# Turning half of the context on TensorE, and running the three-pass products pass by pass

**Trace summary.** The page is one execution under the profiler, slowest core; times in us unless marked ns, Lnnn a source line. Parts: engine busy times, 40 slices in busy tenths (PEclk is TensorE's granted clock), DMA queues, the critical chain, the costliest instruction groups (busy, mean ns, idle before and its releaser), DMA issues.

```text
span 106.1 us, 1059 instructions; the slowest of 8 cores (100.2 to 106.1 us)
## 1 busy us (share of the span) xinstructions
PE 86.0 (81%) x346; PEld 57.5 (54%) x346; DVE 68.1 (64%) x122; ACT 55.9 (53%) x83; POOL 18.0 (17%) x36
## 2 busy tenths in 40 slices
PE   0019659963599999999799999998629999999980
PEld 0013033410459784777576874664417858996980
DVE  0514699675777899669475929707979486907700
ACT  5005799695699437180769495309900518625000
POOL 5003200030003046000002000000062000399400
PEclk9999995899998888888888888888886688888888
DMA  0969999999999999999999999600000000000041
GB/s 1 175 213 295 332 330 358 289 309 329 319 335 292 334 295 350 338 329 321 329 300 324 329 347 323 216 22 0 0 0 6 0 0 0 0 0 0 6 148 49
DMA packets 6341, 21.08 MB, mean 199 GB/s; under 512 B 960, under 2 KB 1216, under 8 KB 6336
## 3 DMA queue, kind: packets, MB, share of 16 engines
q1 hardware_dynamic: 6336, 21.01, 62.8%
HBM read 20.48 MB, written 0.52 MB: 198 GB/s over the span
## 4 chain that ended last, share of the span: by engine, by line
PE 62%; DMA 14%; DVE 9%; SPq 5%; ACT 4%; issue 3%; DVEq 0%; ACTq 0%
PE acc_a L677 19%; DMA ctx_raw<-ctx 14%; PE acc_b L677 14%; PE aux L677 5%; PE acc_b L814 4%; SPq L202 4%; PE tp L669 4%; PE acc_b L736 4%; DVE ctx_lo L322 2%; PE aux L861 2%; PE acc_b L747 2%; PE acc_a L842 2%; PE aux L755 2%; PE acc_a L833 1%; DVE x_sb L380 1%
## 5 line engine op out<-in xcount | busy, mean ns | idle before, releaser
L569 ACT ACTIVATE y<-ctx_raw,small 128x1024 f32<-128x1024 f32 x8 | 9.9, 1235 | 7.4 <-DMA ctx_raw<-ctx 7.4
L305 DVE TENSOR_TENSOR t_lo<-tp,t_hi 128x512 fp32r<-128x512 f32 x8 | 5.5, 692 | 11.4 <-ACT t_hi L526 11.4
L317 DVE TENSOR_TENSOR ctxt_lo<-ctxt,ctxt_hi 128x1024 fp32r<-128x1024 f32 x8 | 9.7, 1222 | 2.4 <-ACT ctxt_hi L546 2.4
L328 DVE TENSOR_TENSOR w_lo<-w,w_hi 128x1024 fp32r<-128x1024 f32 x7 | 8.7, 1267 | 3.5 <-ACT w_hi L558 3.5
L526 ACT ACTIVATE t_hi<-tp 128x512 fp32r<-128x512 f32 x8 | 4.8, 599 | 11.2 <-PE tp L669 11.2
L690 PE MATMUL acc_a<-x_sb,x_unit 128*128 128x512 f32 x4 | 3.8, 1093 | 7.6 <-DMA x_sb<-x 7.6
L311 DVE TENSOR_TENSOR w_lo<-w,w_hi 128x1024 fp32r<-128x1024 f32 x6 | 9.3, 1580 | 0.2 <-ACT w_hi L540 0.2
L677 PE MATMUL acc_b<-w_hi,t_hi 128*128 128x512 f32 (+1 forms) x20 | 9.0, 449 | 0.0
L677 PE MATMUL acc_a<-ctxt_hi,t_hi 128*128 128x512 f32 x16 | 8.0, 502 | 0.7 <-DVE t_lo L305 0.7
L546 ACT ACTIVATE ctxt_hi<-ctxt 128x1024 fp32r<-128x1024 f32 x8 | 8.0, 1047 | 0.3 <-DMA ctxt<-ctx_t 0.3
L677 PE MATMUL acc_b<-w_hi,t_lo 128*128 128x512 f32 (+1 forms) x20 | 7.6, 378 | 0.0
(11 more groups left out here) (165 smaller groups left out, 194.4 us busy)
## 6 DMA issues: line engine op xcount, KB each, us to landing
w<-w_t SPq DMA_DIRECT2D x16, 512.0 KB, 15.6
ctx_raw<-ctx SPq DMA_DIRECT2D x8, 512.0 KB, 11.5
ctxt<-ctx_t SPq DMA_DIRECT2D x8, 512.0 KB, 20.1
bias<-b SPq DMA_DIRECT2D x2, 512.0 KB, 18.7
bb<-bb_t SPq DMA_DIRECT2D x2, 512.0 KB, 18.4
a<-a_t SPq DMA_DIRECT2D x1, 544.0 KB, 18.8
x_sb<-x SPq DMA_DIRECT2D x1, 512.0 KB, 6.3
a<-a_t SPq DMA_DIRECT2D x1, 512.0 KB, 17.8
```

The lines of the kernel that those rows point to most:

```text
L305: nc.vector.tensor_tensor(out=lo, in0=bank(g).rearrange("p (k r) -> p k r", k=KH), in1=hi.bitcast(F32), op=ALU.subtract).then_inc(lo_done, 1)
L317: nc.vector.tensor_tensor(out=ctxt_lo[:, h, pk(i), :], in0=ctxt[:, h, pk(i), :], in1=ctxt_hi[:, h, pk(i), :].bitcast(F32), op=ALU.subtract ...
L328: nc.vector.tensor_tensor(out=w1_lo[:, h, pk(i), :], in0=w1[:, h, pk(i), :], in1=w1_hi[:, h, pk(i), :].bitcast(F32), op=ALU.subtract).then ...
L569: nc.scalar.activation(y2[:, k % RING, :], ctx_raw[:, k, :], ACT.Identity, bias=z2_mid, scale=inv_s2, accum_out=y2_sum[:, k:k + 1]).then_i ...
```

**Starting point.**

- median of 3 runs: 105.49 us (104.89 to 109.15)
- the profiled execution, its slowest core (core 3): span 106.1 us
- spans of the 8 cores: 100.2 to 106.1 us
- mean granted TensorE clock: core 3: 0.844; cores 4 to 7: 0.949 to 0.966
- TensorE busy: 86.0 us, 81% of the span
- VectorE, ScalarE, GpSimd busy: 68.1, 55.9, 18.0 us
- moved by DMA: 21.08 MB, at about 290 to 350 GB/s from 10 to 65 us
- chain that ended last: TensorE 62%, DMA 14%, VectorE 9%, ScalarE 4%

**Computes.**

```python
def reference(x, ctx_4096, ...):
    def fake_quant(x, scale, zp):
        q = jnp.clip(jnp.round(x / s + z), 0.0, 255.0)
        return (q - z) * s
    # 1: product of the rounded rows and the rounded context
    x = x + fake_quant(_layernorm(x)) @ fake_quant(ctx_4096)
    # 2: linear, plus low-rank terms of the top 2 of 8 experts
    n = _layernorm(x)
    x = x + (n @ base_w.T + base_b + 2.0 * lora_out(n, gate_w, lora_A, lora_B))
    # 3: softmax attention on the raw context
    n = _layernorm(x)
    x = x + softmax(n @ ctx_4096.T) @ ctx_4096
    # 4: linear, plus the weighted sum of 8 low-rank terms
    n = _layernorm(x)
    x = x + (n @ W.T + bias + lora(n, lora_A, lora_B, lora_weights))
    return x
```

**Modification.** Of the transposed context, only the columns that belong to the last four context tiles are fetched (`FETCHED`, 4 transfers of 512 KB, laid out by quarters); those of the first four are made by TensorE, 4 transposes to a PSUM bank, from the rows that are loaded anyway (`turn`), and ScalarE and VectorE split them from PSUM (`turned_high`, `turned_low`) during the quantised product. The quantisation scalars and the first bias come as single rows over ScalarE's queue and are spread over the partitions by a matmul with ones. Rounding and clipping are done by writing signed bytes (`y8`, `y1`); GpSimd turns six of the eight context tiles from bytes into bfloat16, VectorE the first and the last, and the last tile arrives in two halves. All pieces are split into high and low parts, none is multiplied whole. The three passes run one after the other over a piece or more (`HIGH`, `LEFT_LOW`, `RIGHT_LOW`), each with its own wait. The means' eight transposes become one. `w1` pieces are fetched as soon as the matching `w0` piece is read, `ctx_high` follows the same count, and the orders on all engines are new. ScalarE takes the first half of the values out of PSUM, and GpSimd adds it to x.

The diff, cut to its core:

```diff
-    MID, QTOP = 128.0, 127.0
-    MAGIC = 12582912.0
+    MID = 128.0
...
-    W0_WHOLE = [(0, 0), (1, 1)]
-    W0_DMA = [(0, 1), (0, 0)] + ALL[2:]
-    W0_SPLIT = [p for p in ALL if p not in W0_WHOLE]
-    CTX_WHOLE = 2
-    W1_ORDER = [(0, 0), (0, 1), (1, 0), (0, 2), (1, 1), (0, 3), (1, 2), (1, 3)]
-    W1_SPLIT = W1_ORDER[1:]
+    PIECE = [(h, i) for h in range(2) for i in range(PIECES)]
+    TURNED = [(t, j) for t in (0, 2, 1, 3) for j in range(2)]
+    FETCHED = [(q, j) for j in range(2) for q in (2, 3)]
...
+        turned_bank = lambda t, j: (tp, acc_b)[t % 2][:, j, :]
+        turned_cols = lambda m, t, j: m[:, t // 2, ks(j), t % 2 * P:(t % 2 + 1) * P]
...
-            sp.dma_start(scalars, q_scalars.partition_broadcast(P)).then_inc(scalars_in, 16)
             sp.dma_start(x_sb[:, :], x).then_inc(x_in, 16)
-            for k in range(KT):
+            for k in range(KT - 1):
                 sp.dma_start(ctx_raw[:, k, :], ctx[k * P:(k + 1) * P, :]).then_inc(ctx_in[k], 16)
-            for h, i in W0_DMA:
+            for h in range(2):
+                sp.dma_start(ctx_raw[:, KT - 1, cs(h)], ctx[(KT - 1) * P:KT * P, cs(h)]).then_inc(ctx_last_in[h], 16)
+            for h, i in PIECE:
                 sp.dma_start(w0[:, h, pk(i), :], w0_t[:, h, pk(i), :]).then_inc(w0_in[h, i], 16)
-                if (h, i) == (0, 2):
+                if (h, i) == (0, 1):
                     sp.dma_start(a0[:, :, :], a0_t).then_inc(a0_in, 16)
-            sp.dma_start(bias[:, :], b0.partition_broadcast(P)).then_inc(b0_in, 16)
-            sp.dma_start(bb0[:, :], bb0_t).then_inc(bb0_in, 16)
-            for h, i in ALL:
-                sp.dma_start(ctxt[:, h, pk(i), :], ctx_t[:, h, pk(i), :]).then_inc(ctxt_in[h, i], 16)
-            sp.dma_start(coef_raw, lora_w).then_inc(coef_in, 16)
+                if (h, i) == (1, 1):
+                    sp.dma_start(bb0[:, :], bb0_t).then_inc(bb0_in, 16)
+            for q, j in FETCHED:
+                sp.dma_start(ctxt[:, q, ks(j), :], ctx_t[:, q - 2, ks(j), :]).then_inc(ctxt_in[q, j], 16)
             sp.dma_start(a1[:, :, :], a1_t).then_inc(a1_in, 16)
-            for h, i in W1_ORDER:
-                if (h, i) == W1_ORDER[0]:
-                    sp.wait_ge(ffn0_done, 2)
+            for n, (h, i) in enumerate(PIECE):
+                sp.wait_ge(w0_read, n + 1)
                 sp.dma_start(w1[:, h, pk(i), :], w1_t[:, h, pk(i), :]).then_inc(w1_in[h, i], 16)
             sp.dma_start(bb1[:, :], bb1_t).then_inc(bb1_in, 16)
...
+            pool.wait_ge(q_affine_ready, 1)
+            nc.gpsimd.tensor_scalar(y1[:, :], x_sb[:, :], q_scale, q_shift, ALU.mult, ALU.add).then_inc(y1_ready, 1)
+            for k in range(1, KT - 1):
+                pool.wait_ge(y8_ready, k + 1)
+                nc.gpsimd.tensor_copy(q2[:, k, :], y8[:, k, :]).then_inc(q2_pool, 1)
...
-            def round_to(dst, v):
-                return nc.vector.tensor_scalar(dst, v, MAGIC, MAGIC, ALU.add, ALU.subtract)
-            def clip(q):
-                return nc.vector.tensor_scalar(q, q, QTOP, -MID, ALU.min, ALU.max)
+            def turned_low(t, j):
+                dve.wait_ge(turned_hi, TURNED.index((t, j)) + 1)
+                nc.vector.tensor_tensor(out=turned_cols(ctxt_lo, t, j),
+                                        in0=turned_bank(t, j).rearrange("p (k r) -> p k r", k=KH),
+                                        in1=turned_cols(ctxt_hi, t, j).bitcast(F32), op=ALU.subtract).then_inc(turned_lo, 1)
...
-            for k in range(KT - 1):
-                dve.wait_ge(y2_ready, k + 1)
-                own(round_to(q2[:, k, :], y2[:, k % RING, :]))
-                clip(q2[:, k, :]).then_inc(q2_ready, 1)
...
+            dve.wait_ge(y8_ready, 1)
+            nc.vector.tensor_copy(q2[:, 0, :], y8[:, 0, :]).then_inc(q2_dve, 1)
+            turned_low(0, 0)
+            turned_low(0, 1)
+            dve.wait_ge(y1_ready, 1)
+            nc.vector.tensor_copy(q1[:, :], y1[:, :]).then_inc(q1_ready, 1)
+            dve.wait_ge(q1_tr_done, 1)
+            nc.vector.tensor_copy(q1_t[:, :, :], acc_b[:, 1, :].bitcast(BF16).rearrange(
+                "p (k r) -> p k r", k=KT)).then_inc(q1_t_ready, 1)
+            turned_low(2, 0)
+            dve.wait_ge(q1_sum_done, 1)
+            nc.vector.tensor_scalar(row_bias, acc_b[:, 0, 0:1], row_f, col_const, ALU.mult,
+                                    ALU.add).then_inc(row_bias_ready, 1)
+            turned_low(2, 1)
+            dve.wait_ge(ctx_last_in[1], 16)
+            own(nc.vector.tensor_scalar(y8[:, KT - 1, cs(1)], ctx_raw[:, KT - 1, cs(1)], inv_s2, z2_mid, ALU.mult, ALU.add))
+            dve.wait_ge(y8_ready, KT)
+            for h in range(2):
+                nc.vector.tensor_copy(q2[:, KT - 1, cs(h)], y8[:, KT - 1, cs(h)]).then_inc(q2_dve, 1)
+            turned_low(1, 0)
+            turned_low(1, 1)
...
             x2_half(0)
-            ctxt_low((0, 0))
+            w0_low(1, 3)
+            dve.wait_ge(mean_tr_done, 1)
+            nc.vector.tensor_tensor(out=mean_rows[:, :].rearrange("p (k r) -> p k r", k=KT),
+                                    in0=acc_a[:, 1, 0:P].unsqueeze(1).to_broadcast([P, KT, P]),
+                                    in1=tile_mask[:, :].unsqueeze(2).to_broadcast([P, KT, P]),
+                                    op=ALU.mult).then_inc(mean_rows_ready, 1)
             split_low(("x2", 0))
-            ctxt_low((0, 1))
+            ctxt_low(2, 0)
             x2_half(1)
             dve.wait_ge(x2_ready, 2)
...
             score_half(0)
-            ctxt_low((1, 3))
+            ctxt_low(3, 1)
+            ctx_low(2)
             split_low(("e", 0))
-            for k in range(2, 4):
-                ctx_low(k)
+            ctx_low(3)
+            ctx_low(4)
...
+            w1_low(0, 0)
             x3_half(0)
-            w1_low(W1_ORDER[1])
+            x3_half(1)
             split_low(("x3", 0))
-            x3_half(1)
-            w1_low(W1_ORDER[2])
             split_low(("x3", 1))
...
             def ctx_high(k):
-                if k == CTX_WHOLE:
-                    act.wait_ge(ffn0_done, 2)
+                act.wait_ge(w0_read, k + 1)
                 nc.scalar.activation(ctx_hi[:, k, :], ctx_raw[:, k, :], ACT.Copy).then_inc(ctx_hi_done, 1)
 
-            def w1_high(p):
-                h, i = p
-                act.wait_ge(w1_in[p], 16)
-                if p == W1_SPLIT[0]:
-                    act.wait_ge(qk_done, 2)
+            def w1_high(h, i):
+                act.wait_ge(w1_in[h, i], 16)
+                act.wait_ge(qk_done, h + 1)
                 nc.scalar.activation(w1_hi[:, h, pk(i), :], w1[:, h, pk(i), :], ACT.Copy).then_inc(w1_hi_done, 1)
 
+            def quantise(k):
+                act.wait_ge(ctx_in[k], 16)
+                nc.scalar.activation(y8[:, k, :], ctx_raw[:, k, :], ACT.Identity, bias=z2_mid, scale=inv_s2,
+                                     accum_out=y2_sum[:, k:k + 1]).then_inc(y8_ready, 1)
...
+            quantise(0)
+            turned_high(0, 0)
+            turned_high(0, 1)
+            quantise(1)
+            quantise(2)
+            turned_high(2, 0)
+            quantise(3)
+            turned_high(2, 1)
+            quantise(4)
+            quantise(5)
+            quantise(6)
+            act.wait_ge(ctx_last_in[0], 16)
+            nc.scalar.activation(y8[:, KT - 1, cs(0)], ctx_raw[:, KT - 1, cs(0)], ACT.Identity, bias=z2_mid, scale=inv_s2,
+                                 accum_out=y2_sum[:, KT - 1:KT]).then_inc(y8_ready, 1)
+            turned_high(1, 0)
+            turned_high(1, 1)
...
             exponentials(0)
-            ctx_high(2)
-            raw_rows(("e", 0), e_raw_done)
+            ctx_high(5)
             split_high(("e", 0))
-            ctx_high(3)
-            ctx_high(4)
+            ctx_high(6)
+            w1_high(0, 0)
+            ctx_high(7)
             exponentials(1)
             nc.scalar.activation(first_w, max_gap, ACT.Exp, scale=rstd[2]).then_inc(first_w_ready, 1)
+            w1_high(0, 1)
             split_high(("e", 1))
-            for k in range(5, KT):
-                ctx_high(k)
-            for p in W1_SPLIT[:2]:
-                w1_high(p)
-            raw_rows(("x3", 0), x3_raw_done)
+            act.wait_ge(mean3_ready, 1)
+            for h in range(2):
+                act.wait_ge(pv_first, h + 1)
+                nc.scalar.activation(rows[:, cs(h)], acc_b[:, h, :], ACT.Identity, bias=neg_mean3,
+                                     scale=first_f).then_inc(first_values, 1)
+            w1_high(0, 2)
+            w1_high(0, 3)
+            for i in range(PIECES):
...
+            def turn(t, j):
+                pe.wait_ge(ctx_in[t], 16)
+                for i in range(KH):
+                    k = j * KH + i
+                    last = nc.tensor.transpose(turned_bank(t, j)[:, i * P:(i + 1) * P],
+                                               ctx_raw[:, t, k * P:(k + 1) * P], ident[:, :])
```

(212 more changed lines are left out.)

506 lines of the change are left out of this document (244 added, 262 removed).

**After the run.** Run time went down by 5.1%.

The changed kernel takes 99.25 us (median of 4 runs, 98.62 to 99.97), where the kernel before takes 105.6 us; the ratio is 0.9492, with a 95% interval of 0.9424 to 0.956. The profiled execution took 98.62 us, and its slowest core has a span of 96.6 us, against 106.1 us before. On cores 4 to 7, whose mean clock was 0.95 to 0.97 in both, the median span falls from 100.5 to 95.6 us.

A forecast was written before the change was run, and what follows sets the result against it. The prediction held the kernel to wait for context tiles up to about 21 us and be bound by TensorE from 29 us; -0.4 -2.6 -0.9 -3.1 +2.5 = -4.5 us gave 101.0 us, range 97.5 to 104.5.

The forecast's parts named there:

- The wait for low parts: Values: TensorE's 3.1 us wait for low parts should go, as passes needing none come first; -3.1 us.
- Whole tiles: TensorE's matmuls: ten half-tiles formerly multiplied whole are split, two tiles costing 1.57 us instead of 2.10; -2.6 us.
- the means' transposes: TensorE: eight transposes taking 1.05 us become one; -0.9 us.
- New waits: Added waits for the second half of x2 and the first split of x3; +2.5 us together.
- 1.0 for x2: The second half of x2 stands behind several VectorE splits; about 1 us added.
- 1.5 for x3: ScalarE has six high parts of 1.05 us ahead of x3's first split, so TensorE stands for 1.5 us.
- The head: Stage up to x1: last tile's eviction halved, one rounding step gone, against slower GpSimd scaling and casts; -0.4 us.
- GpSimd's casts: Quantised product: 2.3 us casts delay it 3 us; with VectorE delays, 107 us; slower by over 2% given 0.11.
- 0.5 us of whole tiles: Second linear layer: its part of the 2.6 us saved by splitting tiles formerly multiplied whole; 0.5 us.

**Why the prediction was right, and where its reasons were not.**

Forecast were 101.0 us, in a range of 97.5 to 104.5; measured were 99.25, a ratio of 0.9492 (0.9424 to 0.956). The side was right and the time lies in the range. That the sum came so near is in part luck: the reason of its largest term was wrong, several terms were mis-sized, and the clock behind a wait, which stood in no term, made up for much of it.

**The main cause: context splits moved ahead of the softmax.** The last pass ends 6.0 us earlier (98.2 to 92.2 us, median of the cores). Of these, 3.65 come off the values stage, between the scores and the second linear layer, which falls from 19.75 to 16.1 us. Before the change no context tile was split when the first exponential began, and TensorE then waited 3.5 us for low parts (core 5). Afterwards five of eight high parts are done by then. When the splits alone were put back behind the first exponential (all eight tiles, where six had been split late before), the stage took 19.0 us and the kernel 101.47 us, where the changed kernel on the same chip took 97.19. ScalarE and VectorE have the time because half of the transposed context is turned by TensorE and split beside the quantised product: with the whole of it fetched again, the stage took 18.9 us and the scores 16.35 instead of 14.85. One part of the change in this stage was not put back alone: ScalarE and GpSimd now add the first half of the values to x, for which VectorE took 1.43 us before.

**The wait for low parts, -3.1 us: wrong in reason, and too large.** The prediction said that it goes because the passes that need no low part now come first. The wait fell from 3.5 to 1.6 us on core 5, and from 3.1 to 1.7 on the slowest cores. With the passes put back tile by tile in that product, the kernel took 96.84 us, not more than the changed kernel's 97.19. And with the pass order alone put into the kernel before, the wait fell to 0.7 us, but TensorE then waited 1.7 us for VectorE's additions, its clock fell to 0.50 behind that on most cores, and that kernel took 108.34 us, with 107.96 measured beside it. The step that failed is this one: the rows showed that low parts came late, and the order was credited, where the earlier splits on both engines did the work. A tile-by-tile order has little to wait for when the low parts are there.

**Whole tiles and the means' transposes, -2.6 and -0.9 us: mis-sized.** The single transpose takes 0.13 us instead of 1.05, and no whole tile is left, as forecast. But the whole tiles were priced on a core at a clock of 0.81. On core 5, at 1.0, two half-tiles take 1.72 us whole and 1.39 in six passes, so the ten give back an estimated 1.65 us. And in the first linear layer, where 1.05 of the first term and all of the second lie, the stage went from 19.65 to only 19.5 us. TensorE, which waited at most 0.3 us there before, now waits 1.35 us (0.5 for a low part of the weight, 0.2 for a high part, 0.5 ahead of the low-rank product), and its clock averaged 0.85 from 36 to 48 us on core 4. At a clock of 1.0 throughout, the same program does the stage in 18.65 us.

**New waits, +2.5 us: 1.0 for x2 was 0.7, and 1.5 for x3 was on another engine.** The wait for x2 was 0.7 us on the slowest core, but on core 5 TensorE stood no longer in the scores than before (1.1 us in all both times). x3's transposes wait for VectorE, 0.8 us. ScalarE's six high parts, which the prediction named, end at 75.9 us, just as the first transposes finish, so they cost nothing visible; they are the next wall. With GpSimd's additions left out VectorE came free a microsecond earlier, and TensorE then waited 1.73 us for ScalarE, with the stage at 16.1 us as before.

**The head, -0.4 us: about right.** It changed by 0.55 us, and by as much the other way when the same program was taken again. GpSimd's casts, the way in which the time might have ended on the other side, take 1.06 us each at 1024 columns, not up to 2.3: eight times the columns took 3.7 times the 0.289 us of the 128-column cast (which reads another type), and eight times that price was too much.

**The second linear layer, 0.5 us of whole tiles: 1.5 us measured.** On core 5 TensorE waited 0.8 us there before, for a low part of the weight, and does not wait now; and 0.4 us of x3's transposes lay in this stage and now lie in the one before. No run takes these apart.

**What the prediction left out: the clock behind a wait.** Before the change, TensorE's waits for low parts on core 5 were (us in total, times, longest):

```profile
PE aux L677 <- DVE ctx_lo L322: 3.5, 3, 2.0
```

The 3.9 us behind the longest (window, length, busy time of each engine, PEclk, DMA share, GB/s):

```profile
75.36:79.26 3.90, 3.90 (x11) 3.07 (x12) 3.31 (x4) 0.00 (x0) 1.09 (x2) 0.56 0.00 0
```

The granted clock was 0.56 on average, and a pass took 0.43 us there instead of 0.23. In the changed kernel the clock in the stage is 0.99. Eight passes lie in that stretch, so 8 x 0.2 = 1.6 us of the 3.5 us that the stage lost on that core are this. Another 0.9 us are less waiting in all (3.5 to 2.6 us, x3's new wait included), and the rest is less work, the whole tiles among it. The Trainium skill, "TensorE: Matmul & The Clock Gate", section "What's actually happening", says that the clock has two states, 1.2 and 2.4 GHz, chosen by how busy TensorE has been; the passes of 0.43 and 0.23 us in this trace agree with two such levels. The granted clock of 0.81, at which all eight cores of the changed kernel ran from 38 to 48 us in its first take, is neither of them.

**What to carry to other kernels.**

Where an engine waits for operands that others prepare, ask when these start to be prepared, and what would free the preparing engines earlier; reordering the consumer helps only as far as something else is not next in line. Work that is moved into a stretch in which transfers are the bound (here transposes and splits beside the quantised product) is paid for there and gives its time back in a later stage that is short of just those engines: with the turning left out, the stages up to the scores were 1.4 us shorter, and the scores and the values stage 4.3 us longer. Before an expected gain is booked, look at the instruction that stands next in the queue of every other engine at that point: here three of them ended within 4 us of each other (VectorE's last low part at 72.1 us, GpSimd's addition at 73.3, ScalarE's high parts at 75.9).

**What the runs showed of the hardware.**

- GpSimd and VectorE get in each other's way. A VectorE subtraction of two SBUF tensors of 128x1024 takes 1.22 us alone and 2.31 while GpSimd adds two SBUF tensors; with the addition left out it takes 1.22 again. The first low part of the first weight shows the same, 2.45 us under GpSimd's addition of the bias, and TensorE waits 0.5 us for it. The Trainium skill, "SBUF — State Buffer", section "SBUF: two separate sides", says that a VectorE instruction with two SBUF inputs and a GpSimd instruction that reads SBUF take a shared pair of ports in turn, each for its whole length; the trace agrees, with 2.31 against 1.22 us.
- The same wait does not cost every core the same clock: behind one wait of 1.7 us, at the same place of the same program in one execution, with GpSimd's additions left out, four cores ran the next stage in 14.5 us and four in 16.1.
- The same program ran at 0.95 and at 1.0 of the full clock in two takes, 99.25 and 97.19 us. The two linear layers and the scores, in which the first take fell to 0.81, were 0.35 to 0.85 us apart, and the values stage, at 0.99 to 1.0 in both, was unchanged at 16.1 us. What set the lower clock in the first take is not shown.
